# Squaring the projected queries and keys before VectorE reads them, for every tile of the local attentions

**Profile.** The page is one execution under the profiler, slowest core; times in us unless marked ns, Lnnn a source line. Parts: engine busy times, 40 slices in busy tenths (PEclk is TensorE's granted clock), DMA queues, the critical chain, the costliest instruction groups (busy, mean ns, idle before and its releaser), DMA issues.

```text
span 487.1 us, 11381 instructions; the slowest of 8 cores (481.8 to 487.1 us)
## 1 busy us (share of the span) xinstructions
PE 437.6 (90%) x4677; PEld 270.8 (56%) x4677; DVE 325.3 (67%) x812; ACT 221.4 (45%) x406; POOL 168.2 (35%) x233
## 2 busy tenths in 40 slices
PE   6899987899989998999978998899978998998787
PEld 2466663466546674666534663466753634677435
DVE  5878467685574476774576856988656378885652
ACT  3865421554341204554435543456652444676320
POOL 3684002640100001000121002999821149995230
PEclk9999999999999999999999999999998999999988
DMA  5858000001000000000000000000000000000001
GB/s 128 200 133 239 11 25 14 1 4 26 17 1 1 0 1 0 3 2 5 25 18 1 1 2 1 0 1 3 4 3 0 0 1 0 3 3 3 0 1 43
DMA packets 12055, 11.28 MB, mean 23 GB/s; under 512 B 6066, under 2 KB 9060, under 8 KB 12004
## 3 DMA queue, kind: packets, MB, share of 16 engines
q1 hardware_dynamic: 12004, 10.56, 8.5%
HBM read 8.45 MB, written 0.52 MB: 18 GB/s over the span
## 4 chain that ended last, share of the span: by engine, by line
PE 53%; DVE 31%; ACT 9%; issue 4%; POOL 2%; DMA 1%; DVEq 0%; POOLq 0%
PE bank_o L748 5%; PE bank_s L735 4%; PE bank_s L720 4%; DVE row_max L826 3%; DVE keys L1677 3%; DVE keys L1670 3%; DVE floored L1682 3%; DVE probs L828 3%; PE bank_o L1124 3%; PE bank_s L1111 3%; PE bank_s L1744 2%; PE bank_o L1756 2%; PE bank_s L1105 2%; PE bank_j L362 2%; PE bank_s L312 2%
## 5 line engine op out<-in xcount | busy, mean ns | idle before, releaser
L410 POOL TENSOR_TENSOR root<-var,minus_half 128x4 f32<-128x4 f32 x16 | 16.2, 1018 | 192.8 <-DVE var L385 192.8
L826 DVE TENSOR_REDUCE row_max<-bank_s 128x16 f32<-128x1024 f32 x32 | 39.2, 1224 | 22.0 <-PE bank_s L720 21.8
L796 ACT ACTIVATE probs_t<-bank_s 128x512 f32<-128x512 f32 x64 | 34.8, 595 | 30.3 <-PE bank_s L735 30.3
L1632 POOL TENSOR_TENSOR keys<-keys 128x1024 f32<-128x1024 f32 x16 | 37.8, 2366 | 20.4 <-DVE keys L1677 20.4
L805 ACT ACTIVATE probs<-probs 128x1024 f32<-128x1024 f32 x32 | 33.8, 1056 | 18.8 <-DVE probs L828 18.4
L735 PEld LDWEIGHTS bank_s<-ident,probs 128*128 128x128 f32 x256 | 27.7, 141 | 25.8 <-ACT probs L805 24.2
L828 DVE TENSOR_TENSOR probs<-bank_s,row_max 128x1024 f32<-128x1024 f32 x32 | 39.2, 1225 | 1.1
L735 PE MATMUL bank_s<-ident,probs 128*128 128x128 f32 x256 | 34.8, 279 | 2.9 <-ACT probs L805 2.8
L720 PE MATMUL bank_s<-keys,q_t 64*64 64x512 f32 x256 | 34.6, 596 | 1.3 <-ACT probs_t L796 0.7
L748 PE MATMUL bank_o<-values,probs_t 128*64 128x18 f32 x1024 | 35.6, 212 | 0.0
L748 PEld LDWEIGHTS bank_o<-values,probs_t 128*64 128x64 f32 x1024 | 32.4, 138 | 5.2 <-issue 4.7
(11 more groups left out here) (316 smaller groups left out, 1015.1 us busy)
## 6 DMA issues: line engine op xcount, KB each, us to landing
w<-in_moe SPq DMA_DIRECT2D x3, 512.0 KB, 6.5
w_qkv<-in_wqkv SPq DMA_DIRECT2D x2, 768.0 KB, 6.1
keys<-k_t SPq DMA_DIRECT2D x64, 16.0 KB
w_up<-in_up SPq DMA_DIRECT2D x2, 341.0 KB, 6.3
x<-in_x_in SPq DMA_DIRECT2D x2, 256.0 KB, 5.3
ctx<-in_ctx_t SPq DMA_DIRECT2D x2, 256.0 KB, 5.1
mask<-in_mask_l SPq DMA_DIRECT2D x8, 64.0 KB, 5.9
w_lo<-in_lo SPq DMA_DIRECT2D x2, 256.0 KB, 6.6
```

Of the source, the lines that this page charges most:

```text
L796: act.activation(st.probs_t[:, c * PAIRS // 2:(c + 1) * PAIRS // 2, :], turned_4[:, c, :, :], ACT.Copy).then_inc(pt_ready.sem, 1)
L826: dve.tensor_reduce(st.row_max[:, :], scores_3, AX, ALU.max).then_inc(max_ready.sem, 1)
L1632: pool.tensor_tensor(a, a, crossed_qk, ALU.add).then_inc(rotated.sem, 1)
```

**Old kernel.**

| what | before |
|---|---|
| median of 3 runs | 487.38 us (486.61 to 488.6) |
| the profiled execution's own time | 488.79 us |
| span of its slowest core | 487.1 us |
| TensorE busy | 437.6 us (90%) |
| VectorE busy | 325.3 us (67%) |
| ScalarE busy | 221.4 us (45%) |
| GpSimd busy | 168.2 us (35%) |
| squares of queries and keys (L1569), 16 | 16.4 us busy, 1024 ns each |
| 128x1024 rotary product (L1670), 16 | 19.5 us busy, 1218 ns each |

**Reference program.**

```python
h = shift_token(x)                                   # half of the channels come from the token before
q, k, v = split(h @ wqkv)                            # 128 -> 3 * 512
q = q / norm(q) * q_scale;  k = k / norm(k) * k_scale    # norm over the 64 channels of a head
q = q * cos * scale + rotate_half(q) * sin * scale
k = k * cos / scale + rotate_half(k) * sin / scale
attn = softmax(mask(8 * q @ k.T))
x = x + (attn @ v) @ wo
h = layernorm(shift_token(x)) @ w1 + b1
x = x + (a * gelu(g)) @ w2 + b2                      # a, g = split(h)
```

**Patch.**

`FIRST` is the number of tiles of a stream for which ScalarE squares ahead of VectorE's products. It becomes `GT`, which is 4, all tiles of a stream. With it, the square of tiles 2 and 3 moves from step 4 to step 0 of ScalarE's program, which puts it in front of the other stream's `copy_turned_qk`. It waits for the projection and no longer for the products; the products wait for the square; and TensorE waits for the products and no longer for the square before it writes the banks again. No instruction that computes is added or taken away.

```diff
-            FIRST = 2
+            FIRST = GT
 
             def wait_read(pe, t):
 
                 if t < FIRST:
                     pe.wait_ge(products.sem, products.at(3 * (t + 1)))
                 else:
                     pe.wait_ge(squared.sem, squared.at(t + 1))
```

**Predicted.** In mid local attention no engine had much room, TensorE being busy 25.50 of 26.00 us. Three late squares a layer cost 1.4 us, less about 0.2: 1.2 a layer, 487.4 + 2.4 = 489.8 us, range 487.4 to 491.8.

**Effect.** New time over old: 1.0067, so slower.

The changed kernel takes 490.52 us in the median (490.47 to 490.69) against 487.19 us for the kernel before (four executions of each): a ratio of 1.0067, with a 95% interval of 1.0050 to 1.0084, or 2.4 to 4.1 us more. Some executions on this chip were disturbed, in the later runs many of them, and every ratio here uses the undisturbed ones alone.

What follows compares the result with a forecast made beforehand.

Steps and rivals of the forecast that it cites:

- The copies slip by the part of the square that doesn't fit: ScalarE, local attention: the moved square runs until about 339.6 us, so the other stream's copies start some 0.47 us later.
- TensorE has no slack there, so the scores slip as much: TensorE, local attention: mask and scores start 0.05 us after the copies end, so they and the next projection slip 0.47 us.
- The first moved square of a layer is hidden: Each layer's first moved square costs nothing, as VectorE waits 0.44 us for the second stream's first scores anyway.
- About 0.2 us a layer comes back: Regained where TensorE waits 0.29 us for VectorE after the last moved square and where the exponential no longer follows the square.
- The sum: Three squares cost 3 x 0.47 = 1.4 us, about 0.2 returns: 1.2 us a layer, 2.4 in two, 489.8 us in all.
- The way to the other side: Square fits ScalarE's idle 1.62 us; exponential starts about 0.2 us earlier in eight half rounds: 485.8 us; faster by over 0.5%: 0.07.
- VectorE's later start: VectorE's products in local attention can't start before about 339.7 us instead of 339.39, and later still in the next half rounds.

**Why the prediction was right, and which term was off.**

The change costs 1.37 us in each of the two local attentions, and the kernel takes 490.52 us in place of 487.19. The main cause is the place of the square in ScalarE's program. Moved ahead of VectorE's products it also stands ahead of the copies of the other stream's turned queries and keys, and TensorE can't start the scores without them. With ScalarE occupied in that place for nearly the same time (by a copy of 1.06 us within SBUF that stands in for the square of 1.02) and VectorE freed of its wait, a local attention takes 65.43 us, against 65.36 us with the change and 63.99 us before.

- **The copies slip by the part of the square that doesn't fit.** The prediction had the square start when the projection ends and push the copies back by 0.47 us. They started 0.48 us after the projection before and 0.96 us after it with the change. Right. The Trainium skill says in "PSUM — Partial Sum Buffer", section "Engine vs sequencer instructions", that the queues of ScalarE, VectorE and GpSimd are strictly first in, first out. The trace agrees: the copies' first transposes are there at 0.48 us, and ScalarE still takes them at 0.96.
- **TensorE has no slack there, so the scores slip as much.** This too was predicted. Counted from the first product of the attention, the masks that TensorE writes ahead of the scores start 0.48, 0.96 and 1.44 us later than before in three half rounds that follow each other (26.57, 33.97 and 41.22 us in place of 26.09, 33.01 and 39.78). Right, to a few hundredths.
- **The first moved square of a layer is hidden.** Right, but the reason given was half of it. It was that VectorE waits 0.44 us for scores there anyway: 0.27 us of that did become the wait for the square, and the score maximum starts 20.96 us into the attention in both. By the loop that sets the pace, it costs nothing because the copies aren't late: at this tile the other stream's transposes come later, ScalarE is idle for 0.49 us between the square and the copies, and these start 18.92 us into the attention in both. With two squares moved in a layer, one of them this one, the attention lost 0.41 us, and not half of 1.37.
- **About 0.2 us a layer comes back. This is the term that was mis-sized.** Only 0.08 us does: the slip is 1.44 us at the third masks and 1.36 us at the transposes of the attention weights in the next half round. The prediction counted on TensorE's wait of 0.29 us for VectorE's residual add as room. But VectorE was 1.36 us late itself, so the wait only shrank to 0.22 us. It also counted on an exponential that no longer stands behind the square. In two of the three half rounds the exponential still stood behind the copy of the turned weights, which came late with TensorE (1.35 us in the third), and in the middle one it waited for VectorE's own subtraction of the maxima. VectorE's wait for it was 0.77 us in each steady half round before and 0.81, 0.69 and 0.82 us with the change.
- **The sum.** Predicted were 1.2 us a layer and 2.4 us in two; measured were 65.36 - 63.99 = 1.37 us and 65.36 - 64.00 = 1.36 us, so 2.7 us. The median rose by 490.52 - 487.19 = 3.3 us, with an interval of 2.4 to 4.1 us. The 2.7 us lie in that interval; what the other 0.6 us are, if they are anything, stays open. The stretch between the two attentions takes 26.8 us on some cores and 28.5 us on others in both profiles (granted clock 1.00 on cores 0 and 1 and 0.94 on cores 2 and 7 of the kernel before), so a difference of that size needs no part of the change. The predicted 489.8 us came 0.7 us short of 490.5, inside its range, and the forecast of slower was right.
- **The way to the other side**, a kernel that gets faster, supposed that the square fits in ScalarE's idle 1.62 us. Most of that time lies ahead of the projection's end, when the square has no data yet. Of use were only the 0.48 us between the projection and the first transposes. A square cut to 256 columns (0.38 us) does fit: the attention then took 63.92 us and the kernel 487.13 us, a ratio of 1.0001 to the kernel before (0.9986 to 1.0015). That is 0.07 us less a layer and not the 0.8 that this way hoped for: the masks start 26.09, 33.01 and 39.77 us into the attention, as before, so TensorE's own loop through the copies already held that pace.
- **VectorE's later start was given no cost of its own.** For the change that comes out right, but the wait is not small by itself. Held alone at three tiles of a layer, with ScalarE's order as before, VectorE cost 0.74 us a layer. In the changed kernel that is no addition: without its wait the attention got no shorter (65.43 us). At the last moved tile VectorE waits 0.38 us for the square, while TensorE is already late by more.

**What to carry to other kernels.**

When an instruction is moved forward on an engine that works in order, look at what then stands behind it, in the other stream too, and not at the pair that the move is about. The room for it is the time from the arrival of its own data to the arrival of the next instruction's data, here 0.48 us of an idle stretch of 1.62, and what is longer falls on whoever waits for the next one. And where two loops are nearly as long as each other (here a half round of 6.77 us on TensorE, from one projection's end at 331.87 us to the next at 338.64, and of 6.85 us on VectorE), do not count a gap in one as room for the other's delay: both come late together.

**What the runs showed that was not expected.**

- VectorE held alone, with the square in its old place and the products waiting for the other stream's copy, brings up a third loop. A half round takes 7.00 us in place of 6.85, and in the later half rounds VectorE shows almost no idle time ahead of the held products. In the chain of that run (start us, us, what) TensorE's projection starts behind VectorE's subtraction of the maxima, and the held products behind the copy:

```profile
336.68 0.70 DVE wide L1701
...
337.51 1.10 PE bank_s L1469 x2
338.61 0.86 PE bank_s L1470 x2
339.47 0.45 PE bank_s L1498 x4
...
339.94 0.60 ACT probs_t L1589
...
340.63 1.22 DVE keys L1675
```

  From one held product to the next this is 340.63 - 333.63 = 7.00 us, still under the 7.25 us of the loop through the late copies, which fits that the two costs don't add up.
- Taking VectorE's wait away while ScalarE stays occupied gained nothing: 65.43 us against 65.36 us, and 65.44 against 65.36 in the second layer. The 0.07 us more go with ScalarE's 128x1024 copy within SBUF, at 1.06 us, against 1.02 us for the square out of PSUM: each of the three waits ahead of the masks is 0.03 us longer (0.62 against 0.59).
